# A four-layer graph kernel: x2 and the column sums spread quadrant by quadrant, panel 1's bank emptied behind four transposes, beta added once e is made

## The chip, the cores and the metric

The kernel runs on one core of one Trainium2 chip. The metric is the time of one execution on the device in microseconds; the number given for a kernel is the median of several executions. The kernel before took 1125.97 us (median of 3 executions, 1125.43 to 1126.74).

## The reference

x is 5120 x 64 and adj is 5120 x 5120, both fp32. Four layers follow each other, each with a layer normalisation over the 64 features behind it. Cut to what matters:

```python
# layer 0: the long product, adj is used twice
e = concat([pu * (diag_u * x_u @ W_u) + x_u, pi * (diag_i * x_i @ W_i) + x_i])
h = adj @ (adj.T @ e)
x = layernorm(x + layernorm(h) * ln_gamma + ln_beta + x)
# layer 1: adj.T, with column degrees
deg = adj.sum(axis=0) + 1
z = (x @ W) / sqrt(deg)
x = layernorm(x + relu((adj.T @ z + z) / sqrt(deg) + b))
# layer 2: adj once more
x = layernorm(x + 1.0 - 0.1 * x - 0.01 * sum(x * (adj @ x), axis=1))
# layer 3: the last neighbours of every row, weighted by powers of two
support = x @ weight
mask = adj != 0; rank = cumsum(mask, axis=1)
out = (mask * 0.5 ** (k - pos), zero where pos <= 0) @ support + bias
x = layernorm(x + out)
```

## The kernel before

The kernel reads adj three times in effect, as two passes over fp32 columns and one over a mask. It is written with explicit semaphores: each engine runs its own list of instructions in the order in which the code writes them, and a wait holds up everything behind it on that engine.

A **pass** goes over 20 **panels** of 256 columns (NP = 20). A panel is loaded in ten groups of 4 row blocks (NG = 10, 512 KB each) into the one buffer `nat`. Two halves of work are done for it:

- `first_half` on TensorE adds 40 products of `ez` with the panel into the bank `tacc` (line 494). That is adj.T @ e in pass 1 and adj.T @ z in pass 2.
- VectorE copies `tacc` to `tT` (`take`, line 1045) and turns the panel's ten groups, 32 x 32 at a time, into the buffer `at` (`turn_quads`, line 1051). ScalarE zeroes `tacc` (`clear_tacc`, line 798).
- `back_turned` on TensorE turns `tT` back (line 520). VectorE reduces the result to `tv` (line 1086), in pass 1 the column sums, in pass 2 input of x2, which `x2_of` makes in some twelve small operations with ScalarE in between (lines 1194 to 1216).
- `spread` on ScalarE copies the four 32-row quadrants x of `tv` to the other three quadrants q, 12 copies (line 814). One semaphore, `trep_ready`, tells TensorE that all 12 are done.
- `second_half` on TensorE multiplies these with the turned panel in 8 blocks c (c = j * 4 + x): `quad_adds` (line 536) for four banks of h and `extra_adds` (line 549) for the fifth. Behind block c = 1 it waits until `tacc` of the next panel was cleared, and there it does `back_turned` for the next panel.

The order on TensorE is first_half(p + 1), second_half(p), first_half(p + 2), and so on; the middle panels are in a hardware loop of two panels a turn, the first and the last ones are written out. In pass 1 ScalarE also adds up the degrees of the panel (`degrees`, line 825, eight copies with an accumulator), and VectorE writes its mask (`masks`, line 1059), which goes to DRAM.

At the end of a pass stands `last_adds`: a wait for all 12 copies, the extra adds of all 8 blocks (then `bank_done` is 1, and `extra_out` on ScalarE empties that bank), then the quad adds of the 8 blocks, with the first `turn_group` of the finished bank behind one of them (`turn_at`), then `bank_done` is 2 and `main_out` on VectorE and ScalarE empties the other banks. In pass 1, VectorE does `first_norm_ends(0)` (lines 1149 and 1151) ahead of its `main_out` (line 1126), and ScalarE squares the group that was turned first (line 780).

At the start, `make_e` on VectorE (lines 1035 and 1037) makes the five groups of e, while GpSimd adds beta to `xb`, five additions (line 405), as soon as each group of `xb` is there. For panel 1 of pass 1, VectorE turns eight groups, then does `take`, then the last two, then the reduction at line 1086.

Behind pass 2 stand the groups' products and norms (lines 1252 to 1282) and four row groups that read the mask back (lines 736, 738, 957, 1338, 703). SyncE issues all large DMAs.

Of the kernel before, what the change touches and what calls it, by code (L numbers as in the profile page):

```python
# [43 lines left out]
def resnorm_kernel(nc, x, adj, W_u, diag_u, par_u, W_i, diag_i, par_i, gamma, beta, W1, b1, W3, b3, out):  # L44
# [15 lines left out]
    TAKE = 8  # L60
    BACK_AT = 1
# [16 lines left out]
    with ctx:  # L78
# [81 lines left out]
        trep_ready = [sem(f"trep_ready{s}") for s in range(2)]  # L160
# [208 lines left out]
        def _(pool):  # L369
# [31 lines left out]
            pool.wait_ge(beta_mean, 2)  # L401
            for b in range(NB):
                blk = slice(b * KB, (b + 1) * KB)
                pool.wait_ge(xc_out, b + 1)
                pool.tensor_tensor(xb[:, blk, :], xb[:, blk, :],
                                   bc.rearrange("p (a f) -> p a f", a=1).broadcast_to([P, KB, F]),
                                   ALU.add).then_inc(u_ready, 1)
# [61 lines left out]
        def _(pe):  # L469
# [84 lines left out]
            def operands_are_there(s, p):  # L554

                if s == 0:
                    pe.wait_ge(quad_ready[0], (p + 1) * NG)
                elif not (isinstance(p, int) and p < 2):
                    pe.wait_ge(quad_ready[1], (p - 1) * NG)
                pe.wait_ge(trep_ready[s], p + 1)  # L560

            def second_half(s, p, par_, back_of, first=False):

                operands_are_there(s, p)
                for c in range(C):
                    last = quad_adds(s, par_, c, first, False)
# [23 lines left out]
            def last_adds(s, turn_at):  # L590

                operands_are_there(s, NP - 1)
                par_ = buf(s, NP - 1)
                extra_adds(s, par_, range(C), False, True).then_inc(bank_done[s], 1)
                for c in range(C):
                    last = quad_adds(s, par_, c, False, True)
                    if c == turn_at:
                        turn_group(s, 0)
                last.then_inc(bank_done[s], 1)

            def first_pass():
# [12 lines left out]
                last_adds(0, 3)  # L614
# [12 lines left out]
            def second_pass():  # L627
# [4 lines left out]
                last_adds(1, 1)  # L632
# [134 lines left out]
        def _(act):  # L767
# [39 lines left out]
            def spread(s, p, par_):  # L807
# [3 lines left out]
                for q in range(Q):  # L811
                    for x in range(XS):
# [3 lines left out]
                last.then_inc(trep_ready[s], 1)  # L816
# [163 lines left out]
        def _(dve):  # L980
# [81 lines left out]
            def first_panel(p, par_):  # L1062
# [15 lines left out]
                else:  # L1078
                    turn_quads(0, p, par_, range(TAKE))
                take(0, p)  # L1080
                after = NG - 1 if isinstance(p, int) and p == 0 else NG
                turn_quads(0, p, par_, range(TAKE, after))
                dve.wait_ge(back_done[0], p + 1)
                if not (isinstance(p, int) and p < 2):
                    dve.wait_ge(trep_ready[0], p - 1)
# [105 lines left out]
            def x2_of(p, par_, column_block):  # L1191
# [18 lines left out]
                if not (isinstance(p, int) and p < 2):  # L1210
                    dve.wait_ge(x2_kept, 2 * p - 2)
                    dve.wait_ge(trep_ready[1], p - 1)
# [169 lines left out]
```

## Time and profile before

| | us |
|---|---|
| median of 3 executions | 1125.97 (1125.43 to 1126.74) |
| the profiled execution | 1125.32 |
| its span, first to last instruction | 1123.4 |
| TensorE busy | 1059.8 (94%) |
| VectorE busy | 907.8 (81%) |
| ScalarE busy | 649.0 (58%) |
| GpSimd busy | 70.6 (6%) |
| mean granted clock of TensorE | 0.977 |

Pass 1 lasts to about 402 us of the span, pass 2 from about 439 to 809 us, the row groups from about 827 us. In the rows below, PE is TensorE's matmuls and PEld its weight loads, DVE is VectorE, ACT ScalarE, POOL GpSimd, SPq SyncE's DMA issues. Each logical fp32 matmul stands as two records. "idle before" in square brackets is the time for which the engine did nothing ahead of the row, with what ended it; "issue" means that it was waiting for nothing that the profile shows.

### The profile page before, as it was taken

The numbers are of one execution on the slowest core, as the hardware profiler recorded it, in microseconds if no ns is written. First come the engines' busy times: TensorE is split into PE (matmuls) and PEld (weight loads), VectorE is DVE, ScalarE is ACT, GpSimd is POOL, SyncE is SP. The second block draws the span as 40 slices with busy tenths as digits, with TensorE's granted clock in tenths as the row PEclk, the third lists the DMA queues.
The fourth block names the chain that finished last, engine by engine and source line by source line (L and its number), as shares of the span: only waits on it lengthen the run. The fifth ranks groups of instructions, "written<-read, shape, count | busy, mean of one in ns | idle before, by whom it ended". The sixth has DMA issues, their size and how long they took to land.

```text
span 1123.4 us, 41956 instructions
## 1 busy us (share of the span) xinstructions
PE 1059.8 (94%) x16520; PEld 683.7 (61%) x16520; DVE 907.8 (81%) x1539; ACT 649.0 (58%) x1606; POOL 70.6 (6%) x139
## 2 busy tenths in 40 slices
PE   7789999999999978999999999999679899999995
PEld 6566666666666656556666666666446565655653
DVE  5979999999999974568787887878289768778786
ACT  2676778787878743232323232332257688888784
POOL 3000000000000001010101010110021100000000
PEclk9899999999999989999999999999979999999998
DMA  9999999999999607788898989895830296444301
GB/s 275 350 323 309 356 363 361 360 363 360 366 358 367 220 12 234 254 255 283 280 306 276 311 273 314 274 298 187 162 74 1 63 219 141 95 94 94 70 0 24
DMA packets 267019, 261.87 MB, mean 233 GB/s; under 512 B 26285, under 2 KB 266965, under 8 KB 266965
## 3 DMA queue, kind: packets, MB, share of 16 engines
q1 hardware_dynamic: 266000, 261.00, 76.5%
q8 instruction: 33, 0.54, 0.2%
q10 hardware_dynamic: 964, 0.15, 0.1%
q14 instruction: 22, 0.17, 0.1%
HBM read 232.28 MB, written 27.53 MB: 231 GB/s over the span
## 4 chain that ended last, share of the span: by engine, by line
PE 87%; DVE 7%; ACT 2%; issue 2%; ACTq 0%; POOL 0%; DVEq 0%; POOLq 0%
PE ps L494 29%; PE ps L536 25%; PE ps L703 8%; PE ps L736 7%; PE ps L738 7%; PE ps L549 7%; DVE at L1051 3%; PE ps L487 1%; PE ps L520 1%; PE ps L473 1%; ACT ez L780 1%; DVE wr L1338 1%; DVE hT L1059 1%; PE ps L647 0%; ACT at L957 0%
## 5 line engine op out<-in xcount | busy, mean ns | idle before, releaser
L1051 DVE STREAM_TRANSPOSE at<-nat 128x1024 f32<-128x1024 f32 x380 | 436.7, 1209 | 49.2 <-PE ps L549 49.2
L494 PE MATMUL ps<-nat,ez 128*64 128x256 f32 x3200 | 359.6, 383 | 2.8 <-issue 2.3
L536 PE MATMUL ps<-at,xT 32*64 32x512 f32 x3840 | 336.1, 598 | 2.7 <-issue 2.7
L536 PE MATMUL ps<-at,tv 32*64 32x512 f32 x1280 | 326.1, 598 | 0.0
L494 PEld LDWEIGHTS ps<-nat,ez 128*64 128x64 f32 x3200 | 231.6, 138 | 117.4 <-issue 9.8
L957 ACT ACTIVATE at<-ps 128x512 int16<-128x512 f32 (+1 forms) x480 | 218.2, 529 | 60.7 <-PE ps L738 60.4
L1338 DVE CAST wr<-at 128x512 fp32r<-128x512 bf16 (+1 forms) x480 | 176.7, 400 | 57.4 <-ACT at L957 37.6
L825 ACT ACTIVATE work<-at 128x1280 bf16<-128x1280 f32 x154 | 193.3, 1256 | 0.5
L814 ACT ACTIVATE xT<-tv 32x128 f32<-32x128 f32 x480 | 147.5, 307 | 37.0 <-DVE tv L1214 31.4
L549 PEld LDWEIGHTS ps<-at,xT 32*64 32x64 f32 x3840 | 123.1, 133 | 57.4 <-issue 55.7
L536 PEld LDWEIGHTS ps<-at,xT 32*64 32x64 f32 x3840 | 118.3, 132 | 43.5 <-issue 43.1
L703 PE MATMUL ps<-wr,s 128*128 128x512 f32 (+1 forms) x480 | 133.0, 385 | 3.2 <-DVE wr L1338 3.2
L736 PE MATMUL ps<-nat,rest 128*128 128x512 fp8e4 (+1 forms) x384 | 133.3, 347 | 0.0
L549 PE MATMUL ps<-at,xT 32*64 32x128 f32 x3840 | 126.9, 273 | 6.5 <-issue 6.5
L738 PE MATMUL ps<-nat,upto 128*128 128x512 fp8e4 (+1 forms) x384 | 124.6, 345 | 0.0
L549 PE MATMUL ps<-at,tv 32*64 32x128 f32 x1280 | 116.5, 273 | 6.8 <-ACT ps L798 4.1
L549 PEld LDWEIGHTS ps<-at,tv 32*64 32x64 f32 x1280 | 104.5, 133 | 26.9 <-ACT ps L798 15.7
L798 ACT ACTIVATE ps<-ident 128x256 f32<-128x256 f32 x40 | 15.5, 388 | 174.6 <-DVE tT L1045 174.6
L536 PEld LDWEIGHTS ps<-at,tv 32*64 32x64 f32 x1280 | 96.4, 132 | 29.9 <-issue 29.4
L1059 DVE TENSOR_SCALAR hT<-at 128x2560 fp8e4<-128x2560 f32 x80 | 114.0, 1488 | 0.4
L703 PEld LDWEIGHTS ps<-wr,s 128*128 128x128 f32 x480 | 79.0, 190 | 12.5 <-DVE wr L1338 4.1
L736 PEld LDWEIGHTS ps<-nat,rest 128*128 128x128 bf16 x384 | 37.5, 98 | 49.0 <-issue 19.0
(139 smaller groups left out, 667.4 us busy)
## 6 DMA issues: line engine op xcount, KB each, us to landing
nat<-in_adj SPq DMA_DIRECT2D x390, 512.0 KB, 7.1
mask_t<-hT SPq DMA_DIRECT2D x80, 320.0 KB, 7.1
nat<-mask_t SPq DMA_DIRECT2D x64, 320.0 KB, 6.9
at<-mask_t SPq DMA_DIRECT2D x16, 320.0 KB, 10.0
xa<-in_x SPq DMA_DIRECT2D x5, 256.0 KB, 4.6
ez<-xb SPq DMA_DIRECT2D x16, 80.0 KB, 2.2
out_x<-xa SPq DMA_DIRECT2D x16, 80.0 KB, 2.1
W<-in_L_gnn_W_u ACTq DMA_DIRECT2D x2, 16.0 KB, 3.6
```

The costliest lines, as they stand in the source:

```text
L494: return mm(tacc[h * F:(h + 1) * F, 0:PW], ez[:, k, :], nat[:, k, :], start=opens, stop=(k >= K - 2), skip_group_check=True)
L536: last = mm(hacc[h * F:(h + 1) * F, q * BANK:(q + 1) * BANK], x_of_quadrant(par_, q, x, j), cols[:, h, :, :], start=(first and c == 0), st ...
L549: last = mm(extra[q][h * F:(h + 1) * F, :], x_of_quadrant(par_, q, x, j), cols, start=(first and c == 0), stop=(last_panel and c == C - 1) ...
L703: mm(acc[c], s2[:, K - 1 - n, :], weights(n, c), start=(n == 0), stop=(n == K - 1), skip_group_check=True).then_inc(w_used, 1)
L736: mm(cnt[c], rest[:, :], mask[(n - 1) // KB][:, KB - 1 - (n - 1) % KB, cols], start=False, stop=False, skip_group_check=True)
L738: mm(cnt[c], upto[:, :], mask[n // KB][:, KB - 1 - n % KB, cols], start=(n == 0), stop=False, skip_group_check=True).then_inc(cnt_done, 1)
L814: last = nc.scalar.activation(trep[par_][q * QP:(q + 1) * QP, x, :, :], tv[par_][x * QP:(x + 1) * QP, :, :], copy)
L825: nc.scalar.activation(slot, quad[par_][:, c, :, :], copy, accum_out=degq[:, bass.ds(p, 1), c]).then_inc(deg_done, 1)
L957: nc.scalar.activation(wbits[c][n % 2], cnt[c], ACT.Relu).then_inc(bits_ready, 1)
L1051: V.transpose(quad[par_][:, :, GK * grp:GK * (grp + 1), :].rearrange("p c k a -> p k c a"), nat[:, GK * grp:GK * (grp + 1), :].rearrange(" ...
L1059: V.tensor_scalar(mstage[m].rearrange("p (c k a) -> p c k a", c=2, k=K), quad[par_][:, 2 * m:2 * m + 2, :, :], 0.0, None, ALU.not_equal, s ...
L1338: V.tensor_copy(weights(n, c), wbits[c][n % 2].bitcast(BF16)).then_inc(w_ready, 1)
```

## The change

Four places are touched.

1. `trep_ready` becomes four semaphores for each pass, one for each source quadrant x. `spread` goes over x in its outer loop and raises one after every three copies. `second_half` waits for quadrant c ahead of block c for c = 0 to 3, and no longer for all 12 copies at its top.
2. `last_adds` goes through the quadrants: wait for x, the extra adds of blocks x and x + 4, and for x = 0 and 1 also the quad adds of block x. The quad adds of blocks 2 to 7 follow. The first `turn_group` stands behind block 4 in pass 1 (before: 3) and behind block 3 in pass 2 (before: 1).
3. For panel 1 of pass 1, VectorE does `take` behind four transposes and the reduction behind seven.
4. GpSimd waits for all five groups of e ahead of its five additions of beta.

```diff
@@ gpsimd
             pool.wait_ge(beta_mean, 2)
+            pool.wait_ge(v_ready[0], NB)
             for b in range(NB):
@@ tensor, second_half
-                pe.wait_ge(trep_ready[s], p + 1)
+
+            def spread_is_there(s, p, x):
+
+                pe.wait_ge(trep_ready[s][x], p + 1)
...
                 for c in range(C):
+                    if c < XS:
+                        spread_is_there(s, p, c)
                     last = quad_adds(s, par_, c, first, False)
@@ tensor, last_adds
-                extra_adds(s, par_, range(C), False, True).then_inc(bank_done[s], 1)
-                for c in range(C):
+                for x in range(XS):
+                    spread_is_there(s, NP - 1, x)
+                    adds = extra_adds(s, par_, (x, x + XS), False, True)
+                    if x < XS - 2:
+                        quad_adds(s, par_, x, False, True)
+                adds.then_inc(bank_done[s], 1)
+                for c in range(XS - 2, C):
                     last = quad_adds(s, par_, c, False, True)
...
-                last_adds(0, 3)
+                last_adds(0, 4)
...
-                last_adds(1, 1)
+                last_adds(1, 3)
@@ scalar, spread
-                for q in range(Q):
-                    for x in range(XS):
+                for x in range(XS):
+                    for q in range(Q):
                         if x != q:
...
-                last.then_inc(trep_ready[s], 1)
+                    last.then_inc(trep_ready[s][x], 1)
@@ vector, first_panel
-                    turn_quads(0, p, par_, range(TAKE))
+                    turn_quads(0, p, par_, range(TAKE_1 if isinstance(p, int) else TAKE))
                 take(0, p)
-                after = NG - 1 if isinstance(p, int) and p == 0 else NG
-                turn_quads(0, p, par_, range(TAKE, after))
+                after = NG - 1 if isinstance(p, int) and p == 0 else TAKE_1 + 3 if isinstance(p, int) else NG
+                turn_quads(0, p, par_, range(TAKE_1 if isinstance(p, int) and p == 1 else TAKE, after))
```

TAKE is 8 and TAKE_1 is 4; XS, the number of quadrants, is 4.

VectorE on panel 1 of pass 1, before. STREAM_TRANSPOSE is one group of the panel, COPY tT is `take`, TENSOR_REDUCE tv the reduction to the column sums:

```order
34 L1051 STREAM_TRANSPOSE at<-nat 128x4x8x32 [waits nat_in3]
35 L1051 STREAM_TRANSPOSE at<-nat 128x4x8x32 [waits nat_in4]
36 L1051 STREAM_TRANSPOSE at<-nat 128x4x8x32 [waits nat_in5]
37 L1051 STREAM_TRANSPOSE at<-nat 128x4x8x32 [waits nat_in6]
38 L1051 STREAM_TRANSPOSE at<-nat 128x4x8x32 [waits nat_in7]
39 L1045 COPY tT<-ps 128x256 [waits nat_used0]
40 L1051 STREAM_TRANSPOSE at<-nat 128x4x8x32 [waits nat_in8]
41 L1051 STREAM_TRANSPOSE at<-nat 128x4x8x32 [waits nat_in9]
42 L1086 TENSOR_REDUCE tv<-ps 128x128 [waits back_done0]
43 L1059 TENSOR_SCALAR hT<-at 128x2560 [waits quad_ready0,mask_out0]
```

The same place now (its lines are 12 higher):

```order
34 L1063 STREAM_TRANSPOSE at<-nat 128x4x8x32 [waits nat_in3]
35 L1057 COPY tT<-ps 128x256 [waits nat_used0]
36 L1063 STREAM_TRANSPOSE at<-nat 128x4x8x32 [waits nat_in4]
37 L1063 STREAM_TRANSPOSE at<-nat 128x4x8x32 [waits nat_in5]
38 L1063 STREAM_TRANSPOSE at<-nat 128x4x8x32 [waits nat_in6]
39 L1098 TENSOR_REDUCE tv<-ps 128x128 [waits back_done0]
40 L1063 STREAM_TRANSPOSE at<-nat 128x4x8x32 [waits nat_in7]
41 L1063 STREAM_TRANSPOSE at<-nat 128x4x8x32 [waits nat_in8]
42 L1063 STREAM_TRANSPOSE at<-nat 128x4x8x32 [waits nat_in9]
43 L1071 TENSOR_SCALAR hT<-at 128x2560 [waits quad_ready0,mask_out0]
```

The copy moved ahead of four transposes, and the reduction ahead of three; the three that are passed stand behind the wait for `back_done0`.

TensorE in the last adds of pass 2, before, from the one wait for the spread copies to the first rows behind it, and then around the first turned group (L549 are extra adds, L536 quad adds, L473 on hT the turned group):

```order
717 L549 MATMUL ps<-at,tv 64x128 [waits trep_ready1,quad_ready1]
718 L549 MATMUL ps<-at,xT 64x128 x3
719 L549 MATMUL ps<-at,tv 64x128
720 L549 MATMUL ps<-at,xT 64x128 x4
...
745 L549 MATMUL ps<-at,tv 64x128
746 L536 MATMUL ps<-at,tv 64x512
747 L536 MATMUL ps<-at,xT 64x512 x3
...
753 L536 MATMUL ps<-at,xT 64x512 x2
754 L473 MATMUL ps<-ident,hT 128x128 [waits hT_ready1]
```

And now:

```order
750 L551 MATMUL ps<-at,tv 64x128 [waits trep_ready1_0,quad_ready1]
...
758 L538 MATMUL ps<-at,tv 64x512
...
762 L551 MATMUL ps<-at,xT 64x128 [waits trep_ready1_1]
...
771 L538 MATMUL ps<-at,xT 64x512
...
776 L551 MATMUL ps<-at,xT 64x128 [waits trep_ready1_2]
...
786 L551 MATMUL ps<-at,xT 64x128 [waits trep_ready1_3]
...
795 L538 MATMUL ps<-at,xT 64x512 x2
...
803 L475 MATMUL ps<-ident,hT 128x128 [waits hT_ready1]
```

Two blocks of quad adds moved in between the extra adds, each stretch behind the wait for its own quadrant only. The list of pass 1 is the same, with one block more ahead of the turned group.

## Rows read from the trace of the kernel before

**Rows 1.** Busy time by stretch: us and busy us (instructions) of each engine, PEclk, DMA share, GB/s

```profile
204.00:222.03 18.03, 18.03 (x376) 11.65 (x368) 17.67 (x17) 14.60 (x30) 0.00 (x0) 1.00 1.09 361
540.30:558.33 18.03, 18.03 (x370) 11.65 (x372) 14.54 (x23) 5.51 (x19) 1.91 (x6) 1.00 0.91 287
```

**Rows 2.** Timeline around panel 1 of pass 1: start, us, engine, line, operation, count

```profile
40.81 9.12 DVE L1051 STREAM_TRANSPOSE at<-nat 128x1024 f32<-128x1024 f32 x8
45.98 0.59 PE L536 MATMUL ps<-at,xT 32*64 32x512 f32 x2
48.03 0.19 ACT L825 ACTIVATION_READ_ACCUMULATOR work<-at 128x1 f32 x1
49.85 0.39 DVE L1045 COPY tT<-ps 128x256 f32<-128x256 f32 x1
50.28 0.39 ACT L798 ACTIVATE ps<-ident 128x256 f32<-128x256 f32 x1 [2.06 <-DVE tT L1045]
50.72 0.32 PE L549 MATMUL ps<-at,tv 32*64 32x128 f32 x1 [4.15 <-ACT ps L798]
52.79 5.70 DVE L1059 TENSOR_SCALAR hT<-at 128x2560 fp8e4<-128x2560 f32 x4
61.49 9.13 DVE L1051 STREAM_TRANSPOSE at<-nat 128x1024 f32<-128x1024 f32 x8 [3.00 <-PE ps L549]
```

**Rows 3.** Busy time by stretch, columns as in Rows 1

```profile
50.70:55.00 4.30, 4.28 (x88) 2.71 (x96) 4.30 (x5) 2.06 (x7) 0.00 (x0) 0.60 1.11 353
79.50:82.00 2.50, 2.50 (x87) 2.12 (x94) 0.14 (x1) 2.50 (x6) 0.00 (x0) 1.00 1.09 391
462.00:464.00 2.00, 2.00 (x34) 1.29 (x18) 0.00 (x0) 0.00 (x0) 0.00 (x0) 0.50 0.00 0
```

**Rows 4.** Timeline, weight loads and matmuls behind a gap of TensorE

```profile
57.37 0.13 PEld L536 LDWEIGHTS ps<-at,xT 32*64 32x64 f32 x1 [1.07 <-issue]
79.50 0.32 PE L549 MATMUL ps<-at,xT 32*64 32x128 f32 x2 [2.05 <-issue]
459.88 0.32 PE L549 MATMUL ps<-at,xT 32*64 32x128 f32 x2 [1.91 <-issue]
805.33 0.65 PE L536 MATMUL ps<-at,xT 32*64 32x512 f32 x3 [1.21 <-issue]
```

**Rows 5.** DMA queues in the stretch 54 to 57 us: packets, MB, share

```profile
q1 hardware_dynamic: 1038, 1.03, 107.2%
q8 instruction: 1, 0.02, 2.4%
```

**Rows 6.** Timeline of the start, VectorE, GpSimd, ScalarE and TensorE

```profile
14.59 0.69 DVE L1037 TENSOR_TENSOR ez<-work,xa 128x512 f32<-128x512 f32 x1
15.79 2.94 POOL L405 TENSOR_TENSOR xb<-xb,rows 128x512 f32<-128x512 f32 x2
15.92 1.69 DVE L1037 TENSOR_TENSOR ez<-work,xa 128x512 f32<-128x512 f32 x1
18.24 1.04 DVE L1037 TENSOR_TENSOR ez<-work,xa 128x512 f32<-128x512 f32 x1
22.14 8.85 PE L494 MATMUL ps<-nat,ez 128*64 128x256 f32 x80
23.51 1.24 DVE L1037 TENSOR_TENSOR ez<-work,xa 128x512 f32<-128x512 f32 x1
31.29 0.28 ACT L832 ACTIVATE work<-ps 128x128 f32<-128x128 f32 x1 [8.45 <-PE ps L473]
31.66 0.38 DVE L1045 COPY tT<-ps 128x256 f32<-128x256 f32 x1
32.08 0.39 ACT L798 ACTIVATE ps<-ident 128x256 f32<-128x256 f32 x1 [0.51 <-DVE tT L1045]
```

**Rows 7.** End of pass 1: the turned group, its squares, VectorE's emptying, TensorE's wait

```profile
395.00 0.79 ACT L849 ACTIVATE hT<-ps 128x128 f32<-128x128 f32 x4 [2.88 <-DMA mask_t<-hT]
396.48 1.16 PE L647 MATMUL ps<-center,hT 128*128 128x128 f32 x8
404.11 1.13 PE L647 MATMUL ps<-center,hT 128*128 128x128 f32 x8 [1.71 <-DVE hT L1126]
```

**Rows 8.** End of pass 2: spread, TensorE, and VectorE behind it

```profile
791.48 3.81 ACT L814 ACTIVATE xT<-tv 32x128 f32<-32x128 f32 x12 [1.55 <-DVE tv L1214]
795.43 0.29 PE L549 MATMUL ps<-at,tv 32*64 32x128 f32 x1 [2.66 <-ACT xT L814]
809.11 1.42 DVE L1126 COPY hT<-ps 128x256 f32<-128x256 f32 x4 [17.67 <-PE ps L536]
```

**Rows 9.** Chain of waits, pieces: the 8 blocks of extra adds in pass 1 and 2

```profile
390.76 1.95 PE ps L549 x133
795.43 3.59 PE ps L549 x128
```

**Rows 10.** Chain of waits, steady panel of pass 1: two blocks of quad adds

```profile
91.33 1.90 PE ps L536 x32
```

More of the change, by code:

```diff
@@ L60, in resnorm_kernel @@
     TAKE = 8
+    TAKE_1 = 4
     BACK_AT = 1
@@ L159, in resnorm_kernel @@
         back_clear = [sem(f"back_clear{s}") for s in range(2)]
-        trep_ready = [sem(f"trep_ready{s}") for s in range(2)]
+        trep_ready = [[sem(f"trep_ready{s}_{x}") for x in range(XS)] for s in range(2)]
         deg_done = sem("deg_done")
@@ L1078, in first_panel @@
                 else:
-                    turn_quads(0, p, par_, range(TAKE))
+                    turn_quads(0, p, par_, range(TAKE_1 if isinstance(p, int) else TAKE))
                 take(0, p)
-                after = NG - 1 if isinstance(p, int) and p == 0 else NG
-                turn_quads(0, p, par_, range(TAKE, after))
+                after = NG - 1 if isinstance(p, int) and p == 0 else TAKE_1 + 3 if isinstance(p, int) else NG
+                turn_quads(0, p, par_, range(TAKE_1 if isinstance(p, int) and p == 1 else TAKE, after))
                 dve.wait_ge(back_done[0], p + 1)
                 if not (isinstance(p, int) and p < 2):
-                    dve.wait_ge(trep_ready[0], p - 1)
+                    dve.wait_ge(trep_ready[0][XS - 1], p - 1)
                 V.tensor_reduce(tv[par_][:, :, :].rearrange("p j (g i) -> p j g i", g=2), back_halves, AX_X,
@@ L1211, in x2_of @@
                     dve.wait_ge(x2_kept, 2 * p - 2)
-                    dve.wait_ge(trep_ready[1], p - 1)
+                    dve.wait_ge(trep_ready[1][XS - 1], p - 1)
                 for j in range(JP):
```

## The prediction

> **What bounds the kernel now.** I read the busy time by stretch first. In a steady panel of either pass TensorE is busy for all 18.03 us of 18.03 [rows 1], so there the matmuls themselves are the bound; VectorE stands close behind in pass 1 (17.67 us), and the DMA share is full in pass 1 and not in pass 2. No part of this change takes a matmul away. What it can win stands where TensorE is idle, so I then read the timelines for TensorE's gaps near the places that are edited, and asked of each what ended it. There are two gaps that the edits reach: 4.15 us on panel 1 of pass 1 [rows 2], and 2.66 us ahead of the last adds of pass 2 [rows 8]. At the end of pass 1 there is none ahead of the last adds, since their extra adds follow straight on at 390.76 [rows 9]; there the edits only change an order.
>
> **Sum, place by place.** All against the profiled execution, 1125.32 us (span 1123.4 and 1.92 around it), which is 0.65 under the median of the runs.
>
> *Beta later.* The second additions of e take 1.69, 1.04 and 1.24 us where GpSimd adds beta beside them, and 0.69 us where it doesn't [rows 6]. Put behind e, that gives VectorE 1.00 + 0.35 + 0.55 = 1.9 us. Little of it is on the path: the first half of panel 0 runs from 22.14 for 8.85 us, to 30.99, whatever VectorE does, and the copy of `tacc` stands at 31.66. So at most 0.67 us comes back, and ScalarE's copy at 31.29, done at 31.57, stands ahead of its clearing at 32.08: 0.5 us. Bounds: 0 to 0.67. GpSimd's own additions are read only hundreds of us later. The transposes that they now run beside aren't longer for it as far as the trace goes. The Trainium skill (SBUF — State Buffer, Who interferes with whom) says that a VectorE instruction with two SBUF inputs contends with a GpSimd instruction that reads SBUF, and that one with a single input doesn't. By that rule the whole 1.0 us of the first row is a lock and goes; the trace agrees with it in the 0.69 beside the 1.69.
>
> *Take behind four transposes.* Now: TensorE's last quad adds of block 1 end at 46.57, and it goes on at 50.72, when ScalarE has cleared `tacc` (50.28), which waited for the copy at 49.85, which stood behind eight transposes, 40.81 to 49.93 [rows 2]. Behind four (4.6 us) the copy can be made at 45.4. Next late is ScalarE: its sums of degrees for panel 0 end at 48.22, in front of the clearing. So clearing 48.25, TensorE on at 48.7: 2.0 us earlier, not 4.15. With the 0.5 from the start, since ScalarE's list hangs on the same column sums, 2.5 us. The reduction behind seven transposes stands at 49.5, when its input is there; the three transposes left end at 53.2 instead of 52.8, and the masks behind them (5.70 us) at 58.9. VectorE waits until 61.49 for TensorE now, 3.00 us, so this delay costs nothing as long as TensorE's gain is under 2.6; queued behind the wait for the reduction's input are those three transposes and, on SyncE, the loads of their groups, which are needed only some 15 us later.
>
> Does the 2.5 us reach the end of the half? After the gap TensorE ran at 0.60 of its clock (50.7 to 55), that is at 1.2 GHz for 3.4 of the 4.3 us [rows 3], and at 57.37 it stood again for 1.07 us, "issue" [rows 4]. In the stretch ahead of that, one packet passed on the queue for instructions, beside a data queue at 107% [rows 5]. I read this as TensorE waiting for code that it runs for the first time. Counting records back from there, a block of 256 instructions ends right behind the point where TensorE resumes, so I let the fetch move with the resumption: the code comes 2.5 us earlier. The Trainium skill (Runtime: NRT & Kernel Launch, Instruction fetch mechanics) says that code comes in blocks of 256 instructions, the next fetched while the current one runs, and that crossing into one is mostly hidden. The gap of 1.07 us disagrees with "mostly hidden" here; if it did hold for the shorter path, the sum would be that of the first rival.
>
> The clock: with a gap of only about 2 us it may stay at 2.4 GHz. TensorE then gets to the missing code 1.7 us sooner and waits there 2.8 us, and a gap like that may drop the clock later, where the price of 1.7 us is not hidden. The rows go both ways: after a gap of 2.05 us the clock stayed at 1.00 (79.50), after one of 1.91 it was 0.50 (462) [rows 3, 4]. I charge half of 1.7, 0.85. First place: -2.5 + 0.85 = -1.65, bounds -4.2 (code and clock both fine) and 0 (code doesn't come sooner).
>
> *Last adds of pass 1.* The copies are long done, so the four waits gain nothing. The first turned group now stands behind five blocks of quad adds, not four. A block is 1.90 / 2 = 0.95 us [rows 10]. Its operand is ready at 395.79, TensorE came to it at 396.48 [rows 7], so it wasn't the operand that held it. From it goes the chain squares, variance, root, first norm, and VectorE's emptying behind that; TensorE waits 1.71 us for this one at 404.11 [rows 7]. So all of it moves 0.9 later: +0.9, bounds 0 and +1.0. The two blocks of quad adds put ahead of the bank's emptying move `bank_done` from 392.7 to 394.5, still ahead of 395.00, where ScalarE starts after a DMA.
>
> *Last adds of pass 2.* TensorE stops at 792.77 and waits for all twelve copies (791.48 to 795.29) [rows 8]. A copy is 0.32 us, so quadrant 0 is there at 792.44, 1 at 793.4, 2 at 794.35, 3 at 795.3. TensorE starts at once: extra adds of x = 0 (1.95 / 4 = 0.49) and quad adds (0.95) to 794.2, the same for x = 1 to 795.6, the extra adds of 2 and 3 to 796.6: no gap. The 2.66 us go. So does the half clock that followed: eight blocks of extra adds took 3.59 us here and 1.95 in pass 1 [rows 9], 1.64 us. Quad adds and the turned group are as many as before; its later place costs nothing, since VectorE empties the banks at 809.11 before it reads it.
>
> But again code is missing: "issue" ahead of 805.33 [rows 4]; in weight loads the gap starts at 803.1. By the same count the block before it is entered some 146 records into the last adds, at 797.3 now, at 794.6 in the new order. If the code needs the same 8.0 us from there, it comes 2.7 us earlier; with the shorter queue of mask loads at that time perhaps 4. I take 3.3, and charge 0.7 for the clock behind the longer gap (2 to 3.5 us). Third place: -2.6, bounds -4.5 and 0.
>
> *The new waits.* 3 more in each of 38 halves, 114. Two waits already stand in each half, and the steady panel shows no gap for them (18.03 of 18.03) [rows 1]: 0; at the most 0.01 us each, the resolution of the records, 1.1.
>
> Sum: -1.65 + 0.9 - 2.6 = -3.35. The chain behind pass 2 hangs on that emptying, so it passes on. 1125.32 - 3.35 = 1121.97; on the median, 1125.97 - 3.35 = 1122.6.
>
> **Rivals.**
> First, code and clock cost nothing more: TensorE's gains come whole. Place one 2.5 + 1.7 = 4.2, place three 2.66 + 1.64 + 0.1 = 4.4, less 0.9: -7.7, 1118.3. For it: there are full-speed stretches with unseen code. Against: three issue gaps in the first two loop turns. 0.15.
> Second, only one place pays: VectorE's later masks, or the code, take what panel 1 wins, and the rest is 0.9 - 2.6 = -1.7: 1124.3. For it: issue gaps of 2.05 us follow at 79.50 and could stretch. 0.20.
> Third, slower: the fetch of missing code is set by the full DMA queues and not by when TensorE gets there. Then TensorE only arrives earlier at 57.37 and 805.33 and waits longer, both gains are 0, the longer gaps drop the clock behind each (1.7 + 1.7), and the later turned group adds 0.9: +4.3, 1130.3. It decides for slower once the two fetches together move by less than 4.3 us; with 2.5 and 2.7 forecast the margin is small if the clock also falls in full. Against: the code gap at 57.37 came 6.6 us after TensorE resumed, and the next ones similarly long after a block's entry. 0.05.
>
> **Numbers.** Forecast 0.60, rivals 0.15, 0.20, 0.05. What a measurement of this kernel tells from no change is 0.2%, 2.3 us: faster is under 1123.7. The forecast's own range is 1120.5 to 1124.3, and nearly all but a tenth or so of it is under 1123.7; the second rival is mostly above. Faster 0.55 + 0.15 + 0.06 = 0.76, same 0.19, slower 0.05. The range, 1118.5 to 1124.9, takes in the second rival and the edge of the first.
>
> **What would show it.** Panel 1: the copy at about 45, TensorE back at 48.2 with ScalarE's clearing as releaser; issue gap ending near 55, not at 57.4. The steady panel still 18.03. Turned group of pass 1 0.9 later against the end of the extra adds, and the wait for VectorE's emptying unchanged. Pass 2: no wait for ScalarE ahead of or inside the extra adds, these at full clock, an issue gap of 2 us or more near 801, emptying 3 us earlier against the last spread. The forecast is wrong if a steady panel is longer, or if an issue gap ends where it does now.

## The result and the profile after

The changed kernel took 1116.01 us (median of 5 executions, 1113.90 to 1119.06) against 1125.97 us for the kernel before (5 executions, 1123.58 to 1127.95). The ratio is 0.9917, with a 95% interval of 0.9899 to 0.9936: 9.3 us less, somewhere between 7 and 11. The forecast was 3.35 us less, with a range that ended at 1118.5. The direction was right and the size was not: nearly three times as much came, and more than the most favourable rival (7.7).

The profiled execution of the changed kernel took 1115.53 us, with a span of 1113.7 us. Its busy rows, and the granted clock of TensorE in 40 slices:

```profile
PE 1054.0 (95%) x16520; PEld 679.0 (61%) x16520; DVE 906.6 (81%) x1539; ACT 648.7 (58%) x1606; POOL 69.4 (6%) x139
PEclk9999999999999999999999999999989999999998
```

TensorE has as many instructions to do as before and is busy for 5.8 us less (1059.8 before): a matmul at half clock is a longer matmul, so part of the gain is time at 1.2 GHz that went away. The mean granted clock is 0.985, and was 0.977.

To see where the spans part (1123.4 and 1113.7) I cut both traces at six points that both have. Every cut is the start of a row on the timeline or the chain.

| stretch | before | after | difference |
|---|---|---|---|
| start of the span to panel 5's first half | 120.50 | 118.98 | -1.52 |
| from there to the extra adds that end pass 1 | 270.26 | 270.23 | -0.03 |
| from there to pass 2's second first half | 49.83 | 49.90 | +0.07 |
| from there on, for four panels of pass 2 | 81.68 | 78.48 | -3.20 |
| from there to the last `spread` of pass 2 | 269.21 | 269.21 | 0.00 |
| from there to VectorE's emptying of the bank | 17.63 | 12.03 | -5.60 |
| from there to the end | 314.3 | 314.9 | +0.6 |

The 0.6 at the end was not followed up. The two long steady stretches are the same to 0.03 us. The chain of waits shows one of their panels from half to half (columns: start, us, engine, output, line, count):

```profile
118.98 8.78 PE ps L496 x80
137.02 8.78 PE ps L496 x80
```

137.02 - 118.98 = 18.04 us, as in [rows 1]. The 114 new waits on semaphores that have long been raised cost nothing that can be read.

**The start** went as the forecast had it, almost to the tenth. The timeline of the changed kernel around panel 1, to be held against [rows 2, 4, 6] (columns as there):

```profile
16.18 0.69 DVE L1049 TENSOR_TENSOR ez<-work,xa 128x512 f32<-128x512 f32 x1
24.15 6.28 POOL L407 TENSOR_TENSOR xb<-xb,rows 128x512 f32<-128x512 f32 x5 [8.39 <-issue]
31.37 0.42 DVE L1057 COPY tT<-ps 128x256 f32<-128x256 f32 x1
45.09 0.39 DVE L1057 COPY tT<-ps 128x256 f32<-128x256 f32 x1
47.92 0.37 ACT L810 ACTIVATE ps<-ident 128x256 f32<-128x256 f32 x1
48.34 0.32 PE L551 MATMUL ps<-at,tv 32*64 32x128 f32 x1 [2.15 <-ACT ps L810]
55.28 0.64 PE L538 MATMUL ps<-at,xT 32*64 32x512 f32 x1 [0.51 <-issue]
```

The addition of e at 16.18 takes 0.69 us where the one at 15.92 took 1.69, since GpSimd's five additions now run at 24.15. Panel 0's copy stands 0.29 us earlier. Panel 1's copy is at 45.09, not 49.85, but ScalarE clears the bank only at 47.92, so TensorE resumes 2.38 us earlier and not 4.8. The code that TensorE lacked comes 2.09 us earlier (its gap ends at 55.28, not 57.4). The clock fell all the same (busy time by stretch, columns as in Rows 1; the granted clock is the third number from the end):

```profile
48.30:52.60 4.30, 4.26 (x88) 2.57 (x96) 3.82 (x5) 2.66 (x9) 0.00 (x0) 0.60 1.10 356
```

0.60, as in [rows 3]: a gap of 2.15 us was followed by as much time at 1.2 GHz as one of 4.15. It is not so each time: take_only and turn_back, both described below, had a granted clock of 1.00 in the same place (48.48 to 52.78 and 47.28 to 51.58 us), behind gaps of 1.97 and 1.63 us.

**The end of pass 1** has the turned group later, as forecast. Timeline of TensorE, against [rows 7]:

```profile
395.81 1.16 PE L659 MATMUL ps<-center,hT 128*128 128x128 f32 x8
403.44 0.85 PE L659 MATMUL ps<-center,hT 128*128 128x128 f32 x4 [2.56 <-DVE hT L1138]
```

The extra adds start at 389.21, so the group stands 6.60 us behind them and stood 5.72 behind (396.48 - 390.76): +0.88. From this row to the next that waits for VectorE it is 7.63 us in both kernels (403.44 - 395.81, 404.11 - 396.48). So the chain behind it did move by 0.88; still, the table has only +0.07 for the stretch, to which I come back.

**The end of pass 2** is where most of the surprise is. The timeline of ScalarE's copies and VectorE's emptying, against [rows 8], then the chain of waits between them:

```profile
786.80 3.85 ACT L826 ACTIVATE xT<-tv 32x128 f32<-32x128 f32 x12 [1.55 <-DVE tv L1226]
798.83 1.42 DVE L1138 COPY hT<-ps 128x256 f32<-128x256 f32 x4 [12.06 <-PE ps L538]
```

```profile
787.84 0.75 PE ps L551 x47
788.59 0.89 PE ps L538 x15
789.48 0.43 PE ps L551 x25
790.77 0.87 PE ps L551 x59
793.42 0.59 PE ps L475 x4
794.00 1.00 PE ps L538 x2
795.00 0.05 issue
795.05 3.76 PE ps L538 x62
```

TensorE starts 1.04 us behind the first copy instead of 3.95, extra adds (L551) and quad adds (L538) alternate as the new list has them, and nothing waits for ScalarE in between. The gap for missing code, over 2 us in the weight loads of before (803.1 to 805.33), is short here. The timeline of the weight loads shows it, and the chain has it in the piece of 1.00 us at 794.00:

```profile
795.05 0.14 PEld L538 LDWEIGHTS ps<-at,xT 32*64 32x64 f32 x3 [0.93 <-issue]
```

That was not forecast: I expected 2 us or more there.

**The start of pass 2** won 3.20 us between these two traces with no edit near it. The windows show the clock (the third number from the end), before first, then after:

```profile
440.60:450.00 9.40, 9.40 (x72) 7.12 (x74) 2.06 (x10) 4.75 (x17) 1.86 (x5) 0.82 0.91 286
```

```profile
440.00:448.00 8.00, 8.00 (x82) 6.15 (x86) 1.28 (x7) 4.76 (x17) 1.86 (x5) 1.00 0.94 297
```

Whether that is the change's doing is what repeated executions had to say.

### The profile page after: what moved, and what is told of

Same layout as the page of the kernel before. It is cut to its first block, busy times and chain, and to the rows that moved or that the text cites. A ratio compares the mean times of both kernels' runs of the same rounds, so it can differ in the third digit from the quotient of the medians.

```text
span 1113.7 us, 41956 instructions
## 1 busy us (share of the span) xinstructions
PE 1054.0 (95%) x16520; PEld 679.0 (61%) x16520; DVE 906.6 (81%) x1539; ACT 648.7 (58%) x1606; POOL 69.4 (6%) x139
## 4 chain that ended last, share of the span: by engine, by line
PE 91%; DVE 4%; ACT 3%; issue 2%; ACTq 0%; POOL 0%; DVEq 0%; POOLq 0%
PE ps L496 31%; PE ps L538 26%; PE ps L715 8%; PE ps L748 8%; PE ps L750 7%; PE ps L551 7%; PE ps L489 1%; PE ps L522 1%; PE ps L475 1%; ACT work L837 1%; DVE wr L1350 1%; PE ps L684 0%; ACT ez L792 0%; PE ps L659 0%; ACT at L969 0%
## 5 line engine op out<-in xcount | busy, mean ns | idle before, releaser
L538 PE MATMUL ps<-at,xT 32*64 32x512 f32 x3840 | 335.9, 596 | 1.8 <-issue 1.8
L538 PE MATMUL ps<-at,tv 32*64 32x512 f32 x1280 | 325.6, 596 | 0.0
L496 PEld LDWEIGHTS ps<-nat,ez 128*64 128x64 f32 x3200 | 228.9, 137 | 118.9 <-issue 9.9
L551 PEld LDWEIGHTS ps<-at,xT 32*64 32x64 f32 x3840 | 122.4, 131 | 58.6 <-issue 55.7
L538 PEld LDWEIGHTS ps<-at,xT 32*64 32x64 f32 x3840 | 117.6, 131 | 40.8 <-issue 40.4
L551 PE MATMUL ps<-at,xT 32*64 32x128 f32 x3840 | 125.7, 269 | 6.7 <-issue 6.7
L551 PE MATMUL ps<-at,tv 32*64 32x128 f32 x1280 | 115.0, 269 | 2.1 <-ACT ps L810 2.1
L551 PEld LDWEIGHTS ps<-at,tv 32*64 32x64 f32 x1280 | 103.4, 131 | 22.1 <-ACT ps L810 14.0
L538 PEld LDWEIGHTS ps<-at,tv 32*64 32x64 f32 x1280 | 95.5, 131 | 29.9 <-issue 29.9
```

What stands on the lines that cost most here:

```text
L496: return mm(tacc[h * F:(h + 1) * F, 0:PW], ez[:, k, :], nat[:, k, :], start=opens, stop=(k >= K - 2), skip_group_check=True)
L538: last = mm(hacc[h * F:(h + 1) * F, q * BANK:(q + 1) * BANK], x_of_quadrant(par_, q, x, j), cols[:, h, :, :], start=(first and c == 0), st ...
L551: last = mm(extra[q][h * F:(h + 1) * F, :], x_of_quadrant(par_, q, x, j), cols, start=(first and c == 0), stop=(last_panel and c == C - 1) ...
```

## The experiments

The theory after the result, in three parts: the start and the last adds of pass 2 are separate gains that add up; at the last adds the time is set by missing code, whose fetch goes through DMA queues that hold the loads of the masks, so that what counts is how soon behind the first of these loads TensorE enters the block ahead of the missing one; and the start of pass 2 is chance. The rivals: the half clock behind the wait, not the code, is what made the old last adds long; and the order of adds does it all, with the code a bystander.

Twelve kernels were run. Each ratio is to the kernel before on the same chip in the same session, whose medians were 1125.76, 1126.45 and 1126.15 us.

| kernel | median us | ratio | 95% interval |
|---|---|---|---|
| take_only | 1123.69 | 0.9986 | 0.9970 to 1.0002 |
| beta_only | 1124.95 | 0.9993 | 0.9982 to 1.0004 |
| start_only (both) | 1123.07 | 0.9974 | 0.9961 to 0.9987 |
| spread_only | 1119.91 | 0.9941 | 0.9926 to 0.9956 |
| after_again | 1117.77 | 0.9916 | 0.9899 to 0.9932 |
| before_again | 1127.09 | 1.0005 | 0.9992 to 1.0018 |
| turn_back | 1116.35 | 0.9909 | 0.9885 to 0.9932 |
| warm | 1127.70 | 1.0013 | 0.9999 to 1.0028 |
| late_mask_before | 1122.79 | 0.9963 | 0.9946 to 0.9979 |
| late_mask_after | 1115.22 | 0.9894 | 0.9873 to 0.9915 |
| clear_early | 1114.26 | 0.9895 | 0.9879 to 0.9911 |
| best | 1113.63 | 0.9893 | 0.9877 to 0.9909 |

### One part at a time

take_only is the kernel before with the new order of VectorE for panel 1:

```diff
-                    turn_quads(0, p, par_, range(TAKE))
+                    turn_quads(0, p, par_, range(TAKE_1 if isinstance(p, int) else TAKE))
                 take(0, p)
```

> Of the change only part 3: take behind four transposes and the reduction behind seven, on panel 1 of pass 1. Theory A (each place pays by itself; what the trace after shows at this place is -1.5 us by panel 4): TensorE's wait ahead of the first extra adds falls from 4.15 to about 2.1 us, the first half of panel 5 starts 1.0 to 1.5 us earlier than 120.50, and the median is 1 to 2 us lower. Theory B (the rest of the gain, some 3 us at the start of pass 2 where no instruction was changed, is set off by this earlier start): pass 2 gains those 3 us as well and the median is 4 to 5 us lower. Theory C (those 3 us are the clock's luck from one execution to the next): the start of pass 2 may move either way, the median 1 to 2 us lower.

Measured: 1.6 us less, with an interval that just takes in no change. Its trace has TensorE back at 48.48 and the code's gap ending at 54.86:

```profile
48.48 0.32 PE L550 MATMUL ps<-at,tv 32*64 32x128 f32 x1 [1.97 <-ACT ps L799]
54.86 0.64 PE L537 MATMUL ps<-at,xT 32*64 32x512 f32 x1 [1.61 <-issue]
```

So the code moved along with TensorE's resumption, and panel 5 starts at 118.35. The clock stayed at 1.00 here, and all that it brought was a longer gap for the code, 1.61 us where the changed kernel has 0.51. At the end of pass 2 this trace is an old one, 18.99 us from the first copy to the emptying.

beta_only is the kernel before with one wait more on GpSimd:

```diff
             pool.wait_ge(beta_mean, 2)
+            pool.wait_ge(v_ready[0], NB)
```

> Of the change only part 4, beta added behind e. Theory A: the additions of e take 0.69 us each, and TensorE starts panel 1 of pass 1 about 0.3 us earlier (33.88 against 34.13 in the trace after): median within 0.5 us of before. Theory B (the early start shifts where TensorE's clock falls in panel 1 of pass 1 and pays 1.7 us more): 1.5 to 2.5 us lower.

Measured: 0.8 us less, which can't be told from nothing. Panel 5 starts at 119.60.

start_only has these two edits together:

> Of the change parts 3 and 4 together (take behind four transposes, beta behind e). Four traces with the old start reach panel 5 at 120.5 to 123.2 us (mean 121.9), four with the changed start at 117.6 to 119.2 (mean 118.5). Theory A (the start pays 3.4 us and the profiled execution of the kernel before was a lucky one there): panel 5 at 117.6 to 119.2, median 2.5 to 4 us lower, and with the 6.6 of parts 1 and 2 the whole is accounted for. Theory B (the start pays the 1.5 of the two first traces, the rest of the whole comes from the parts together): median 1 to 2 us lower.

The highest of the four traces with the changed start is 118.98, not 119.2.

Measured: 2.9 us less (1.5 to 4.4), the first of the three that is clearly a gain. Panel 5 starts at 118.58, no earlier than with take alone (118.35), so that beta adds something beside take is not shown.

spread_only is the changed kernel without these two: the four semaphores, the new order in the last adds, and the two turned groups moved.

> Of the change only parts 1 and 2: the four semaphores, the order of spread and the new order of the last adds. Theory A: nothing moves in pass 1 up to the last adds, the first turned group of pass 1 comes 0.9 us later, and the last adds of pass 2 give 5.6 us (2.66 of waiting, 1.64 of half clock behind it, some 1.1 of waiting for code): median 4.5 to 5.6 us lower. Theory B (most of the gain hangs on where the clock falls, not on these waits): 2 to 3 us lower.

Measured: 6.6 us less. Its last adds, from the first copy to the emptying, are 804.99 - 793.55 = 11.44 us:

```profile
793.55 3.85 ACT L824 ACTIVATE xT<-tv 32x128 f32<-32x128 f32 x12 [1.55 <-DVE tv L1224]
804.99 1.42 DVE L1136 COPY hT<-ps 128x256 f32<-128x256 f32 x4 [11.47 <-PE ps L536]
```

What follows: 0.9974 x 0.9941 = 0.9915, where the whole change has 0.9917. The parts add up, and two thirds of the gain belong to the spread by quadrants.

### The two kernels again

> The changed kernel once more, unaltered, to see in a second profiled execution which differences recur. Theory A (the 3 us at the start of pass 2 are the clock's luck): its pass 2 starts with another number of stretches at 1.2 GHz than the one trace after had (one in all between 400 and 470 us), while the wait of 2.1 us on panel 1 and the missing wait at the end of pass 2 stand as they were. Theory B (they belong to the change): the same single stretch again. The median 8 to 11 us lower than before by either.

> The kernel before, unaltered, for a second profiled execution. If its first one was lucky at the start (panel 5 at 120.50) and unlucky at the start of pass 2 (81.7 us from 440.59 to 522.27, where other traces have 78.4 to 81.7), this one has panel 5 at 121 to 123 and a pass 2 start of 78 to 82. Its median against before: no difference.

Both reproduce, 0.9916 and 1.0005. Their traces, with those of the other kernels, answer the question of chance. For the four panels at the start of pass 2, where no kernel differs in an instruction:

| kernel | us |
|---|---|
| before, before_again | 81.68, 78.35 |
| after, after_again | 78.48, 79.83 |
| take_only, beta_only, spread_only | 78.43, 78.38, 81.28 |
| start_only, turn_back | 79.99, 80.02 |
| late_mask_before, late_mask_after | 78.42, 79.63 |
| clear_early, best | 78.32, 78.41 |
| warm (below) | 78.39 |

The values fall near 78.4, 80 and 81.5, in kernels of both kinds. The granted clock sorts them: its mean over the four panels is 0.96 in the two long ones (before and spread_only), 0.98 in the four near 80 and 1.00 in the eight near 78.4. In before the two stretches at half clock stand at 440.6 to 444.1 and 461.1 to 464.6 us, 0.51 in each, so one of them costs about 1.7 us here. The 3.2 us between the first two traces were chance, and the kernel before executed again had none of it. The start has the same grain: with the old start, panel 5 begins at 120.50, 120.97, 121.06 (warm), 122.60 (spread_only) and 123.23 (late_mask_before), mean 121.7; with both edits at 118.98, 118.57, 117.61, 118.40 and 118.58, mean 118.4. So the first two traces understate the gain of the start (1.5 us there, 3.2 on average). The two latest, spread_only and late_mask_before, had a granted clock of 0.66 in 80 to 85 us, where before had 1.00. The three old starts without that stretch have a mean of 120.8, 2.4 behind the new ones, which is what TensorE's earlier resumption (2.38) gives.

### The turned group of pass 1 back where it was

```diff
-                last_adds(0, 4)
+                last_adds(0, 3)
```

on the changed kernel.

> The changed kernel with the first turned group of pass 1 back behind block 3 instead of block 4. Theory A (the chain of squares, root and first norm hangs on it): TensorE comes out of its wait for VectorE's emptying 0.9 us earlier relative to the end of the extra adds, and the median is 0.5 to 1 us under the changed kernel's. Theory B (slack behind it, or the clock, takes this up): the end of pass 1 keeps its length to 0.3 us and the medians are alike.

In the trace the group moved back: the row that waits for VectorE comes 1.69 us after its cause, as in before [rows 7], and not 2.56.

```profile
394.19 1.16 PE L659 MATMUL ps<-center,hT 128*128 128x128 f32 x8
401.82 1.13 PE L659 MATMUL ps<-center,hT 128*128 128x128 f32 x8 [1.69 <-DVE hT L1138]
```

In the time nothing: 1116.35 us, ratio 0.9909, against 0.9917 for the change. Over the stretch from the extra adds to pass 2's second first half, traces of the old order have a mean of 49.9 us (seven, 49.3 to 50.4), those of the later group 50.3 (six, 49.9 to 51.4), and this kernel 50.4. So the step of 0.88 is real where it is made, and in the means at most half of it reaches pass 2; by the time of the kernel it can't be told from nothing.

### Full clock in the old last adds

17 transposes, whose results nothing uses, while TensorE waits for the twelve copies, in the kernel before:

```diff
+                if s == 1:
+                    for _ in range(WARM):
+                        turned(tacc[:, 0:P], ident[:, :])
```

> The kernel before, with 17 more transposes of a constant matrix on TensorE (results unused) in the gap of 2.66 us ahead of the last adds of pass 2; nothing else is changed. Theory A (a good part of the gain there is the clock that doesn't fall): the extra adds behind them take 1.95 us and not 3.59, and the emptying comes 1.6 us earlier or a little more, as the end of the wait, set by ScalarE's copies, stays. Theory B (the clock falls for another reason, or code is what limits this stretch): the extra adds may be quick, but TensorE then waits that much longer for code and the emptying is where it was.

The chain of waits of this kernel:

```profile
792.55 2.03 PE ps L550 x118
796.95 1.43 PE ps L537 x17
798.38 3.53 issue
801.91 6.32 PE ps L537 x79
```

The extra adds run at full clock, 2.03 us and not 3.59 [rows 9]. TensorE then stands for 3.53 us with nothing that the profile shows to wait for, and the emptying isn't earlier: 19.65 us behind the first copy (808.25 - 788.60). The kernel takes 1127.7 us, ratio 1.0013. Two things make this test less clean than it was meant to be. The transposes are instructions too, so the gap now stands 17 matmuls into the second stretch of quad adds and not 34. And the clock fell behind the stall instead of in front of it (busy time by stretch, columns as in Rows 1):

```profile
802.00:806.00 4.00, 4.00 (x48) 1.59 (x56) 0.00 (x0) 0.00 (x0) 0.00 (x0) 0.57 1.12 216
```

There nothing hides it. before_again is the cleaner test, by chance: it has the instructions of before, and that execution had full clock in front of the stall by itself, and behind it as well (1.00 from 802.8 to 806.5).

```profile
793.14 2.03 PE ps L550 x118
797.53 2.71 PE ps L537 x34
800.25 2.54 issue
802.79 3.21 PE ps L537 x49
```

It took 17.38 us, where before took 17.63 and beta_only 17.90, both with the half clock in front. What follows: as long as the missing code sets the end, the half clock in front of it costs at most some tenths, and the first rival (the half clock behind the wait made it long) falls for the kernel before. A half clock behind the stall does cost: warm (19.65), take_only (18.99) and start_only (19.51) have it, with a granted clock of 0.57, 0.60 and 0.59 over the 4 us behind the stall, and are the three longest.

### No mask loads in the queues

SyncE issues the loads of the masks for the row groups while TensorE is in the last adds of pass 2. Here it waits until the last adds are done:

```diff
+            sp.wait_ge(bank_done[1], 2)
             for q in range(NB):
                 load_mask(0, q)
```

> The kernel before, with SyncE's first loads of the mask held back until the last adds of pass 2 are done (about 809 us instead of 793). Theory A (TensorE's issue gap ahead of 805.33 is code that stands behind these loads in full DMA queues): the gap is gone or under 0.5 us and the emptying comes 1 to 2 us earlier; the row groups start in time, since they need the first mask at 826. Theory B (code comes when it comes, whatever the queues hold): the gap stays at about 2 us.

> The changed kernel with the same loads held back until its last adds are done (about 798 us instead of 788). Theory A: its issue gap of 1.1 us near 794 goes, and it is about 1 us faster than the changed kernel if the masks still come in time. Theory B: the gap stays. If the first row group then waits for masks, it shows as TensorE waiting for DMA behind 816 us and the median is higher.

On the kernel before this gives 4.2 us (0.9963, 0.9946 to 0.9979) although the masks come later. The DMA queues of the second behind the entry into the block ahead of the missing one show why (columns: queue and kind, packets, MB, share of 16 engines). The entry is counted, not seen: 256 instructions, weight loads and matmuls, back from the first weight load that had to wait, which is good to about 0.2 us (the length of a block is the one that the prediction counts with). In before, with the entry at 797.0, in 797 to 798 and then in 802.3 to 803.3 us:

```profile
q1 hardware_dynamic: 189, 0.24, 107.4%
...
q1 hardware_dynamic: 178, 0.21, 105.3%
q8 instruction: 1, 0.02, 8.4%
```

In late_mask_before, with the entry at 796.7, in 796.8 to 797.8 us:

```profile
q8 instruction: 1, 0.02, 7.0%
```

By narrower windows the packet starts at 802.5 in before and at 797.3 in late_mask_before. So the packet with the code (q8) moves some 0.6 us behind the entry when the data queue is empty, and 5.5 us behind it when it is full. The first of the mask loads stands at 792.91 in before and at 788.23 in the changed kernel (SyncE's issues on the timeline):

```profile
792.91 13.97 SPq L339 DMA_DIRECT2D nat<-mask_t  x16
```

```profile
788.23 14.65 SPq L340 DMA_DIRECT2D nat<-mask_t  x16
```

| kernel | entry | behind the first mask load | code starts to move | wait in the queue | first copy to emptying |
|---|---|---|---|---|---|
| before | 797.0 | 4.1 | 802.5 | 5.5 | 17.63 |
| after | 789.5 | 1.3 | 792.1 | 2.6 | 12.03 |
| late_mask_before | 796.7 | none | 797.3 | 0.6 | 15.11 |
| late_mask_after | 790.6 | none | 791.1 | 0.5 | 10.93 |

The other executions agree: five traces of the old order have a wait in the queue of 5.5 to 6.0 us, five of the new one 2.2 to 2.7. In both late_mask traces no engine waits for a DMA between 788 and 850 us, so the masks still come in time.

In the chain of late_mask_before the idle piece is gone, and a stretch at half clock stands whole (3.37 us for the extra adds):

```profile
794.96 3.37 PE ps L550 x128
798.33 1.76 PE ps L537 x32
800.09 0.58 PE ps L474 x4
800.67 5.42 PE ps L537 x96
```

What follows: the mask loads cause the stall for code, and the theory of the queue holds. Without them the new order is worth 15.11 - 10.93 = 4.2 us (one execution of each), about the wait of 2.66 and the half clock of 1.64 [rows 8, 9] together: here the clock does count. With them the old order loses 3.2 (mean of five traces of it, 18.3, less 15.11) and the new one 1.0 (mean of five, 11.9, less 10.93). Of the 3.2, the stall alone is 2.5 (the three without a half clock behind it have a mean of 17.6); the rest is the half clock behind the stall in take_only and start_only. That gives 4.2 + 2.2 = 6.4 us for the change, and the rival that the order does it all with the code a bystander is right for two thirds of it only.

The Trainium skill (Runtime: NRT & Kernel Launch, Instruction fetch mechanics) has code come in blocks of 256 instructions, the next fetched while the current one runs, so that a crossing is mostly hidden. The first half agrees with these rows: the packet moves 0.5 to 0.6 us behind a block's entry when nothing is in front of it. The second holds here only with short queues; behind full ones the chains above have gaps of 1.2, 2.5 and 3.5 us.

### Two more steps: clearing early, and both together

At the start the clearing, not the copy, is now late: it stands behind ScalarE's eight sums of degrees. clear_early puts it ahead of the seventh of them, in the changed kernel:

```diff
+                    if c == EARLY and isinstance(p, int) and p == 0:
+                        act.wait_ge(tT_ready[0], 2)
+                        clear_tacc(0)
```

with EARLY = 6, and without the clearing for panel 1 where it stood.

> The changed kernel, and ScalarE clears tacc for panel 1 of pass 1 ahead of its last two degree sums of panel 0, not behind them. Theory A (behind the copy, ScalarE's degree sums are the next bound of that gap): TensorE's wait of 2.15 us ahead of the first extra adds falls to under 0.5, and panel 5 starts 1 to 2.5 us earlier than in the changed kernel's traces (117.6 to 119.2). Theory B (missing code holds TensorE there anyway): the wait goes, the issue gap behind it grows by as much, and panel 5 starts where it did.

```profile
44.91 0.39 ACT L811 ACTIVATE ps<-ident 128x256 f32<-128x256 f32 x1
52.41 0.64 PE L539 MATMUL ps<-at,xT 32*64 32x512 f32 x1 [1.74 <-issue]
59.17 3.18 PE L497 MATMUL ps<-nat,ez 128*64 128x256 f32 x27 [1.44 <-issue]
```

TensorE goes on at 45.52 with no wait for the bank, and the code comes at 52.41, again 6.9 us behind. But the gap for it grew from 0.51 to 1.74 us, and one of 1.44 us stands behind it. Panel 5 starts at 117.02, 1.4 us before the mean of 118.4: 1114.26 us, 0.9895. The interval overlaps with that of the change.

best is the changed kernel with clear_early and the late masks.

> The changed kernel with both: tacc cleared ahead of the last two degree sums, and the first mask loads held back until the last adds of pass 2 are done. Theory A: 2 to 3 us under the changed kernel (1112 to 1115). Theory B: within 1 us of it.

Measured: 1113.63 us, 0.9893 (0.9877 to 0.9909), the lowest median of all. Its interval overlaps with 0.9917 (0.9899 to 0.9936) and with each of its two parts, so it is clearly better than the kernel before, and than the changed kernel only by medians. The two parts (0.9895 and 0.9894) don't add up to more in it: its last adds take 10.93 us as in late_mask_after, and its panel 5 starts only at 118.40. The start did not keep clear_early's 117.02 because of the clock. Both executions run alike up to 76 us, and then best has 3.5 us at half clock, in a place where no stall hides it (best first, then clear_early):

```profile
76.10:79.60 3.50, 3.50 (x76) 2.78 (x62) 0.10 (x1) 3.50 (x6) 0.00 (x0) 0.51 1.09 380
```

```profile
76.10:79.60 3.50, 3.50 (x92) 2.66 (x78) 0.95 (x1) 3.50 (x7) 0.00 (x0) 1.00 1.08 382
```

The next first half starts at 80.03 in best and at 78.42 in clear_early. Why the clock falls in one execution and not in another is open.

## Why the prediction was wrong, point by point

- **What bounds the kernel, where gains can be.** Right. Steady panels are the same to 0.03 us over 270, and both gains stand at the two gaps named.
- **Beta.** Right in mechanism: 0.69 us in place of 1.69, as the row had it, and 0.29 us of it at panel 0's copy, inside the bounds of 0 to 0.67 and under the 0.5 that I took. In the time of the kernel it can't be told from nothing, and beside take it doesn't show at panel 5 either. The rule of the Trainium skill (SBUF — State Buffer, Who interferes with whom) agrees with the trace: all of the 1.00 us went.
- **Take behind four.** The times were right: copy at 45.09 (45), clearing at 47.92 (48.25, less the half microsecond of beta), TensorE at 48.34 (48.2), code at 55.28 (near 55). The size was not: -1.65 forecast, -2.9 measured (start_only, 1.5 to 4.4 less). The term at fault is the charge of 0.85 for the clock. The clock fell as it had before, 0.60 in both, so there was nothing new to charge. And where it didn't fall (take_only, turn_back), TensorE only waited longer for the code, so the half clock in front of it costs little in either case. What remains between 2.4 and 2.9 to 3.2 is within the interval.
- **End of pass 1.** The step of 0.9 was made (0.88). That all of it reaches the end was too much: +0.4 in the mean of the traces, and nothing measurable in time.
- **End of pass 2.** This is the step that failed: -2.6 forecast, -6.4 measured in the traces (-6.6 by spread_only's time), beyond the bound of -4.5. The sentence at fault is "If the code needs the same 8.0 us from there". The entry itself moved as forecast, by 2.8 us against the first copy. From the entry into the block ahead to TensorE's going on it took 8.3 to 8.8 us in the old order and 5.5 in the new one, since the code waits in the queue for as long as loads were piled up in front of it. Its "perhaps 4" in the same paragraph allowed 1.3 us for a shorter queue; 2.5 to 3 is what it was. The second wrong term is the charge of 0.7 for the clock behind a longer gap: the gap became shorter.
- **A bound that was none.** The -4.5 was the wait and the half clock together, on the assumption that the code could at best be hidden. But the old order also paid for the stall for code and, in two executions of five, for a half clock behind it, 3.2 us on average, and one trace shows that only in part. A stall that one gets rid of belongs in the bound.
- **The new waits.** Right, 0.
- **The rivals.** The first was nearest in total (7.7 against 9.3), but it had 4.2 for the start, where 2.9 to 3.2 came, and 4.4 for the last adds, where 6.4 came. The second and third fell: both places pay, and in each kernel the code at the start came 6.4 to 7.2 us after TensorE resumed, so the fetch follows TensorE. The third had a true core, though: the queue does decide how long the fetch takes, at the end of pass 2, and there it worked for the change.

In sum: -2.9 (start) + 0.4 - 6.4 = -8.9, against 9.3 measured. The steps of about 1.7 us at the start of pass 2, near 81 us, and between best and clear_early are stretches at half clock; what stays open is why they come in one execution and not in another of the same instructions.

## What to carry to other kernels

An "issue" gap in code that an engine runs for the first time can be a fetch, and in this kernel its length hung on what lay in the DMA queues when the engine entered the block ahead of it; look for the lone packet of the instruction queue, and for large loads issued within the microseconds before it. Code that is missing hides other costs in front of it (a half clock, a wait) but not those behind it, so price the stall and what it hides together, with and without the stall. And take the bounds from more than one profiled execution where the rows show half-clock stretches: here one execution differed from the next by 3 us in places that no edit touched.

## What the runs showed of the hardware

- The packet with a block of code starts to move 0.5 to 0.6 us after the block ahead of it is entered with empty data queues (late_mask_after, late_mask_before), 2.6 us after with the first large load issued 1.3 us before the entry (after), and 5.5 us after with it issued 4.1 us before (before). With full queues TensorE goes on 2.8 to 3.0 us after the packet starts (802.5 to 805.33 in before, 792.1 to 795.05 in after).
- A gap of 2.15 us and one of 4.15 us of TensorE were both followed by a stretch of 4.3 us at a mean granted clock of 0.60; gaps of 1.97 us (take_only) and 1.63 us (turn_back) in the same place were followed by 1.00.
- Raising TensorE's clock by 17 unused transposes took 1.56 us off the extra adds (3.59 to 2.03) and nothing off the kernel (1.0013): the stall for code took it back, and the granted clock was 0.57 in the 4 us behind the stall.
- The kernel before had the four panels at the start of pass 2 in 81.68 us in one execution and in 78.35 us in another; the mean granted clock of the first 9.4 us there was 0.82 in the slower one.
